# Router of a mixture-of-experts layer: exponentials from silu and tanh, two best experts by maxima, and the router's products split around the first block

## The chip, the cores and the metric

The kernel runs on all 8 cores of one Trainium2 chip. Each core computes two of the 16 sequences on its own, with no exchange between cores. The metric is device time in microseconds of the slowest core; the median of three runs of the kernel before is 170.1 us.

## The reference, cut to what matters

Six residual sublayers, each behind a layer norm: self-attention, hierarchical cross-attention, a mixture of experts, gated linear attention, a masked cross-attention, and a ternary linear layer. All of it is float32. The change is in the third:

```python
shared = silu(x @ shared_w_gate.T) * (x @ shared_w_up.T) @ shared_w_down.T
shared = shared * sigmoid(x @ shared_gate_w.T)
logits = x @ gate_w.T                                   # 16 experts
probs = softmax(logits)
rw, sel = top_k(probs, 2)
rw = rw / rw.sum(axis=-1, keepdims=True)
combine = zeros((N, 16)).at[arange(N)[:, None], sel].set(rw)
gu = einsum('nd,edf->nef', x, w_gate_up)
g, h = split(gu, 2, axis=-1)
h = silu(g) * h
expert_out = einsum('nef,efd,ne->nd', h, w_down, combine)
out = expert_out + shared
```

Here x is the normalised input with 256 features. Of equal logits, top_k takes the one with the lower index. The kernel runs every expert for every token and weighs the results with `combine`, zero for 14 of 16.

## The kernel before, in words

**Blocks.** The shared network has 704 hidden features, cut into NS = 6 blocks of 128 (the last has 64); the NE = 16 experts have 128 each. So the stage has NB = 22 blocks, and each works on both sequences, T = 2 times 128 tokens. `gate_up(b)` on TensorE multiplies the block's gate and up weights with x, `e_silu(b)` on ScalarE and `e_hidden(b)` on VectorE make the hidden rows, `plain_down(b)` (shared blocks and the last expert) or `down(b)` multiplies them with the down weights, and `e_add(b)` on VectorE adds to the residual.

**Halves.** Products of float32 are made as three products of a faster format, fp32r: a number is split into a high part (`ACT.Copy` into an fp32r tile) and a low part (the difference). So `gate_up(b)` needs the high and low part of its weights, `w_high(b)` on ScalarE (L690) and `w_low(b)` on GpSimd (L495), and those of x, `e_x_high(t)` on ScalarE (L703) and `e_x_low(t)` on VectorE (L1660). For b = 0 it runs weights high times x high, weights low times x high, and then weights high times x low, for each of gate and up; it waits for `e_xhigh` of both sequences at its start and for `e_xlow` of both before the first product with x low. `dn_high` and `dn_low` (L500) split the experts' down weights in the same way. The tiles of weights are three deep (NW = 3), so `w_high(b)` waits from b = 3 on until `gate_up(b - 3)` is done.

**The way into the stage.** For each sequence t: `x_out(t)` on TensorE, `x_add(t)` and `ln_stats(L_E,t)` on VectorE, `ln(L_E,t)` on GpSimd (a power, L415), `ln_apply(L_E,t)` on VectorE (L1515), `ln_T(L_E,t)` on TensorE (two transposes into PSUM, L963). From that PSUM bank ScalarE takes `e_x_high(t)` and, once VectorE has taken `e_x_low(t)`, `copy_T(L_E,t)` (L588), which writes xnT in full float32 for the router.

**The router.** On TensorE, behind six dummy products (`keep_warm(6)`, L956), two sequences of `product` (L949) with the 17 columns of `gwT` (16 experts and the shared gate) into bank 4. VectorE copies the logits (L1833), takes their maximum and subtracts it, and ScalarE makes the exponentials of the logits (L819) and of the negated shared gate (L817), both with the table of exp; then it loads the table of silu (L820). On VectorE the generator `route` is called once ahead of the loop, once behind each `e_hidden(b)` of the shared blocks, and once more in the last of them. It counts for each logit how many are greater, or equal with a lower index (L1731 to L1744, tiles of 16 x 16 columns for each sequence, with a constant of 256 columns called `tri16`), keeps those with a count below 2 (L1748), and normalises. `comb` is the tile that `e_add` reads; L1797 is `e_hidden`, L1809 `e_add`.

**Order.** Every engine's order is written out by hand; semaphores (`S["..."]`) tie the engines. TensorE is issued `gate_up(0)`, `gate_up(1)`, and then in the loop over b `gate_up(b + 2)` ahead of the down products of b (L1277 for plain ones, L1290 for split ones). A float32 product shows as two rows in a profile, an fp32r product as one. All loads are issued on the SP queue at the start, in one order, those of the gated attention a little later.

```python
def copy_T(layer, t):                                  # L584, ScalarE
    act.wait_ge(S["ln_T_ps"], nth(layer, t))
    if layer == L_E:
        act.wait_ge(S["e_xlow"], t + 1)
    act.activation(xnT[:, :, t, :], two(ln_ps(layer, t)), ACT.Copy).then_inc(S["ln_T"], 1)
```

## Time and profile before

| | us |
|---|---|
| median of three runs (169.53, 170.1, 171.54) | 170.1 |
| the profiled execution | 169.65 |
| span of its slowest core, core 0 (others 166.9 to 167.7) | 167.8 |
| TensorE busy | 158.9 |
| VectorE busy | 112.7 |
| ScalarE busy | 94.1 |
| GpSimd busy | 82.8 |

The profile is of one execution, on its slowest core. The span runs from that core's first instruction to its last; 1.85 us of the execution's time lie outside it. Busy time of TensorE is modelled, since its products overlap: a row's length is longer than its distance to the next. Times in rows count from the span's start.

### The profile page before, as it was taken

The page shows a single profiled execution, that of the slowest core. Times are in us where ns is not written, and L with a number is a line of the kernel's source. Part 1 is how long each engine was busy: PE and PEld are TensorE (multiplying, and loading weights), DVE is VectorE, ACT ScalarE, POOL GpSimd, SP SyncE. Part 2 cuts the span into 40 slices and gives each one's busy share as a digit, 9 for nine tenths or more (in the row PEclk, how much of TensorE's full clock was granted, in tenths as well). Part 3 has the DMA queues.
Part 4 walks back from the last instruction along what each step waited for, and adds up shares of the span by engine and source line. Part 5 has one row for each costly group of instructions (what it writes and reads, how often), then busy time and mean ns, then how long its engine had stood idle before and what let it go on. Part 6 is the DMA issues. An engine that isn't in the chain of part 4 may idle for free.

```text
span 167.8 us, 3363 instructions; the slowest of 8 cores (166.9 to 167.8 us)
## 1 busy us (share of the span) xinstructions
PE 158.9 (95%) x1128; PEld 140.0 (83%) x1128; DVE 112.7 (67%) x349; ACT 94.1 (56%) x243; POOL 82.8 (49%) x120
## 2 busy tenths in 40 slices
PE   7997999999999999979999999999998999999783
PEld 7986898885867999769998999999995859898553
...
GB/s 126 206 282 304 345 329 367 275 350 339 246 29 4 139 263 120 0 0 0 0 4 2 0 4 0 0 0 4 2 0 0 2 4 0 0 0 0 4 0 63
DMA packets 4240, 15.99 MB, mean 95 GB/s; under 512 B 992, under 2 KB 1408, under 8 KB 3200
## 3 DMA queue, kind: packets, MB, share of 16 engines
...
q8 instruction: 9, 0.15, 0.4%
...
## 4 chain that ended last, share of the span: by engine, by line
PE 72%; DMA 7%; DVE 7%; ACT 5%; POOL 3%; issue 3%; SPq 2%; DVEq 0%; ACTq 0%; POOLq 0%
PE PS L1262 19%; PE PS L949 15%; DMA on_chip_cols<-cols 7%; PE PS L1290 6%; PE PS L1139 5%; PE PS L1020 4%; PE PS L1277 4%; PE PS L1119 3%; PE PS L1097 3%; PE PS L1009 2%; PE PS L963 2%; PE PS L1369 2%; PE PS L1378 1%; ACT on_chip_work L649 1%; ACT on_chip_xnT L588 1%
## 5 line engine op out<-in xcount | busy, mean ns | idle before, releaser
L1262 PE MATMUL PS<-on_chip_halves 128*128 128x256 f32 x258 | 35.3, 287 | 0.0
L1262 PEld LDWEIGHTS PS<-on_chip_halves 128*128 128x128 f32 x258 | 32.7, 192 | 0.6 <-issue 0.3
L495 POOL TENSOR_TENSOR on_chip_halves<-on_chip_e_gu,on_chip_halves 128x512 fp32r<-128x512 f32 x16 | 22.0, 1375 | 4.9 <-ACT on_chip_halves L690 3.8
L415 POOL TENSOR_TENSOR on_chip_ln_rs<-on_chip_ln_varsb,on_chip_mhalf 128x1 f32<-128x1 f32 x12 | 6.7, 557 | 25.6 <-DVE on_chip_ln_varsb L1500 24.5
L588 ACT ACTIVATE on_chip_xnT<-PS 128x256 f32<-128x256 f32 x12 | 4.6, 384 | 21.1 <-PE PS L963 18.0
L1809 DVE SCALAR_TENSOR_TENSOR on_chip_X<-PS,on_chip_comb_sb,on_chip_X 128x256 f32<-128x256 f32 x34 | 15.0, 477 | 0.5 <-PE PS L1277 0.2
L1797 DVE TENSOR_TENSOR on_chip_work<-PS,on_chip_work 128x256 f32<-128x256 f32 (+1 forms) x22 | 9.3, 422 | 8.0 <-ACT on_chip_work L790 7.9
L1290 PE MATMUL PS<-on_chip_halves 128*128 128x256 f32 x90 | 13.1, 283 | 0.0
L790 ACT ACTIVATE on_chip_work<-PS 128x256 f32<-128x256 f32 (+1 forms) x22 | 8.4, 383 | 7.9 <-PE PS L1262 6.3
L1290 PEld LDWEIGHTS PS<-on_chip_halves 128*128 128x128 f32 x90 | 11.8, 192 | 0.0
L495 POOL TENSOR_TENSOR on_chip_halves<-on_chip_s_gu,on_chip_halves 128x512 fp32r<-128x512 f32 (+1 forms) x6 | 7.6, 1288 | 7.7 <-ACT on_chip_halves L690 7.7
L500 POOL TENSOR_TENSOR on_chip_halves<-on_chip_e_dn,on_chip_halves 128x256 fp32r<-128x256 f32 x15 | 11.1, 742 | 0.5 <-ACT on_chip_halves L699 0.5
L649 ACT ACTIVATE on_chip_work<-PS,on_chip_x_bias_sb 128x128 f32<-128x128 f32 x32 | 9.5, 424 | 2.7 <-DVE on_chip_x_bias_sb L1621 2.7
L1801 DVE TENSOR_TENSOR on_chip_halves<-on_chip_work,on_chip_halves 128x256 fp32r<-128x256 f32 x15 | 10.0, 667 | 0.5 <-ACT on_chip_halves L796 0.5
L667 ACT ACTIVATE on_chip_work<-PS 128x512 f32<-128x512 f32 (+1 forms) x16 | 8.8, 603 | 2.5 <-PE PS L1119 2.5
L1537 DVE CUSTOM_DVE_ANT_0 on_chip_work<-PS,on_chip_nA 128x128 f32<-128x128 f32 x32 | 7.2, 287 | 4.4 <-PE PS L1000 4.4
L488 POOL TENSOR_TENSOR on_chip_work<-on_chip_work,on_chip_mx 128x256 f32<-128x256 f32 (+1 forms) x16 | 8.0, 518 | 4.2 <-DVE on_chip_mx L1611 4.2
L690 ACT ACTIVATE on_chip_halves<-on_chip_e_gu 128x512 fp32r<-128x512 f32 x16 | 9.9, 618 | 0.0
L1604 DVE TENSOR_REDUCE on_chip_work<-PS 128x256 f32<-128x512 f32 x8 | 5.5, 686 | 5.0 <-PE PS L1097 4.8
L699 ACT ACTIVATE on_chip_halves<-on_chip_e_dn 128x256 fp32r<-128x256 f32 x15 | 6.2, 416 | 4.4 <-PE PS L1290 4.4
L1139 PE MATMUL PS<-on_chip_vx,on_chip_work 128*128 128x17 f32 x64 | 8.7, 249 | 0.0
L1020 PEld LDWEIGHTS PS<-on_chip_va,on_chip_work 128*128 128x128 f32 x64 | 7.6, 192 | 1.2 <-ACT on_chip_work L621 0.8
...
## 6 DMA issues: line engine op xcount, KB each, us to landing
...
```

The source lines that it names most:

```text
L495: gp.tensor_tensor(half_of(wgu_low[b % NW], b), gate_up_of(b), half_of(wgu_high[b % NW].bitcast(F32), b), ALU.subtract).then_inc(S["w_low" ...
L500: gp.tensor_tensor(wdn_low[:, e % NDN], e_dn[:, e, :], wdn_high.bitcast(F32)[:, e % NDN], ALU.subtract)\
L649: k = act.activation(scores_of(n, 0)[:, i, :], PS[:, S_BANK[n % 3], i * P:(i + 1) * P], ACT.Exp, bias=x_bias[:, n % 2, i:i + 1], scale=flo ...
L690: act.activation(half_of(wgu_high[b % NW], b), gate_up_of(b), ACT.Copy).then_inc(S["w_high"], 1)
L949: m = pe.matmul(ps, lhsT(c), rhs(c), start=(c == 0), stop=(c == chunks - 1))
L1020: m = pe.matmul(PS[:, own(t), h * VW:(h + n) * VW], pT[:, g, (h % 4) * P:(h % 4 + 1) * P], va[:, t, h:h + n, :].rearrange("p h d -> p (h d ...
L1139: k = pe.matmul(PS[:, bank, o:o + VW * max(1, 2 * level)], pT2[:, m % 4, i * P:(i + 1) * P], values, start=True, stop=True)
L1262: m = pe.matmul(ps, half_of(w[b % NW], b)[:, g, c, :], x[:, c, :, :].rearrange("p t k -> p (t k)"), start=(i == 0), stop=(i == len(steps) ...
L1290: m = pe.matmul(down_sum(b, t), h[:, b % NW, t * P:(t + 1) * P], w[:, e % NDN], start=(i == 0), stop=(i == len(halves) - 1))
L1797: dv.tensor_tensor(hh[0:n, b % NH, :], ups, sg[up, b % NU, :], ALU.mult).then_inc(S["hh"], 1)
L1801: dv.tensor_tensor(hh_low[:, b % NW, :], hh[:, b % NH, :], hh_high.bitcast(F32)[:, b % NW, :], ALU.subtract).then_inc(S["hh_low"], 1)
L1809: return dv.scalar_tensor_tensor(out=X[:, t], in0=ps, scalar=comb[:, t, w:w + 1], in1=X[:, t], op0=ALU.mult, op1=ALU.add)
```

## The change

Five things are edited, all in the third sublayer.

1. **TensorE.** A function `router(t)` makes one sequence's logits, into bank 3. `router(0)` stands in front of `ln_T(L_E,1)`, `router(1)` between `gate_up(0)` and `gate_up(1)`; `keep_warm(6)` becomes `keep_warm(2)`. `gate_up(3)`, which writes bank 3, waits for the logits' copy; the wait for `m_k` ahead of the router is gone.
2. **ScalarE.** The table of silu is loaded right behind `w_high(0)`. `w_high(1)` and `w_high(2)` come ahead of sequence 1, `copy_T(L_E,t)` no longer waits for `e_xlow`. The exponentials are made behind the second silu, by e^z = silu(z) / -silu(-z) with z shifted so that it is never above -1, and the sigmoid as (1 + tanh(v/2))/2, so that no other table is needed.
3. **VectorE.** `e_x_low(t)` now waits for `copy_T(L_E,t)`. `route` takes the maximum of 16 columns, among equal ones the lowest index (by a product with `first`, the numbers 16 to 1, and another maximum), masks it, and does the same again. All tiles are 32 columns wide (2 sequences of 16). Two reciprocal and product steps make the exponentials of ScalarE's two silus.
4. **GpSimd.** `w_low(1)` comes ahead of `ln(L_E,1)`; `w_low(2)` waits until `ln_apply(L_E,1)` has written.
5. **Constants.** `tri16` (256 columns) becomes `first` (16 columns).

```diff
 POOL  w_low(0)
       dn_low(0)
       ln(L_E,0)
+      w_low(1)
       ln(L_E,1)
-      w_low(1)
+      gp.wait_ge(S["ln_xn"], nth(L_E, 1))
       w_low(2)
...
 ACT   def copy_T(layer, t):
           act.wait_ge(S["ln_T_ps"], nth(layer, t))
-          if layer == L_E:
-
-              act.wait_ge(S["e_xlow"], t + 1)
...
       w_high(0)
+      act.preload_act_table_set("silu_and_others")
       x_ctxT(1)
...
-      act.wait_ge(S["logits"], 1)
-      act.activation(comb[:, :, NE:NE + 1], lg[:, :, NE:NE + 1], ACT.Exp, scale=-1.0).then_inc(S["exp_l"], 1)
-      act.wait_ge(S["shift_l"], 1)
-      act.activation(lg_exp[:, :, :], lg_exp[:, :, :], ACT.Exp).then_inc(S["exp_l"], 1)
-      act.preload_act_table_set("silu_and_others")
+      def exp_by_silu():
+          act.wait_ge(S["shift_l"], 1)
+          act.activation(comb[:, :, NE:NE + 1], lg[:, :, NE:NE + 1], ACT.Tanh, scale=0.5).then_inc(S["exp_l"], 1)
+          act.activation(lg_neg[:, :, :], lg_exp[:, :, :], ACT.Silu, scale=-1.0).then_inc(S["exp_l"], 1)
+          act.wait_ge(S["exp_l"], 2)
+          act.activation(lg_exp[:, :, :], lg_exp[:, :, :], ACT.Silu).then_inc(S["exp_l"], 1)
...
               if b + NW < NB:
                   w_high(b + NW)
+              if b == 1:
+                  exp_by_silu()
...
 PE    def router(t):
+          pe.wait_ge(S["ln_T"], nth(L_E, t))
+          pe.wait_ge(S["ld_router"], DMA)
+          product(PS[:, 3, t * (NE + 1):(t + 1) * (NE + 1)], lambda c: xnT[:, c, t, :], lambda c: gwT[:, c, :])\
+              .then_inc(S["r_ps"], 1)
...
       m_values()
+      router(0)
       ln_T(L_E,1)
-      keep_warm(6)
+      keep_warm(2)
...
+          elif b == 3:
+              pe.wait_ge(S["logits"], 1)
...
       gate_up(0)
+      router(1)
       gate_up(1)
...
 DVE   def e_x_low(t):
           dv.wait_ge(S["e_xhigh"], t + 1)
+          dv.wait_ge(S["ln_T"], nth(L_E, t))
...
       def route():
           dv.wait_ge(S["logits"], 1)
           dv.tensor_reduce(l1[:, :], lg[:, :, 0:NE], AX, ALU.max).then_inc(S["top1"], 1)
           dv.wait_ge(S["top1"], 1)
-          dv.tensor_tensor(lg_exp[:, :, :], lg[:, :, 0:NE], over(l1[:, :], 2, NE), ALU.subtract)
+          dv.scalar_tensor_tensor(out=lg_exp[:, :, :], in0=lg[:, :, 0:NE], scalar=1.0, in1=over(l1[:, :], 2, NE),
+                                  op0=ALU.subtract, op1=ALU.subtract).then_inc(S["shift_l"], 1)
+          dv.tensor_tensor(gap[:, :, :], lg[:, :, 0:NE], over(l1[:, :], 2, NE), ALU.subtract)
...
+          def lowest_index(n, chosen):
+              dv.tensor_reduce(k1[:, :], key[:, :, :], AX, ALU.max).then_inc(S["ranked"], 1)
+              dv.wait_ge(S["ranked"], n)
+              dv.tensor_tensor(chosen[:, :, :], key[:, :, :], over(k1[:, :], 2, NE), ALU.is_equal)
...
+          dv.scalar_tensor_tensor(out=key[:, :, :], in0=gap[:, :, :], scalar=0.0, in1=over(first, 1, T),
+                                  op0=ALU.is_ge, op1=ALU.mult).then_inc(S["ranked"], 1)
+          dv.wait_ge(S["ranked"], 2)
+          lowest_index(3, rank)
           yield
...
+          dv.tensor_tensor(rank[:, :, :], rank[:, :, :], second[:, :, :], ALU.add).then_inc(S["ranked"], 1)
           yield
+          dv.wait_ge(S["exp_l"], 3)
+          dv.reciprocal(lg_neg[:, :, :], lg_neg[:, :, :]).then_inc(S["selected"], 1)
+          dv.tensor_scalar(comb[:, :, NE:NE + 1], comb[:, :, NE:NE + 1], 0.5, 0.5, ALU.mult, ALU.add)
+          dv.wait_ge(S["selected"], 1)
+          dv.tensor_tensor(lg_exp[:, :, :], lg_exp[:, :, :], lg_neg[:, :, :], ALU.mult)
...
```

TensorE's queue from the first transpose of sequence 1 to the first block, before (L963 is `ln_T`, L956 the dummy products, gwT the router's weights, L1262 `gate_up`; in brackets the semaphores waited for):

```order
L963 MATMUL PS<-on_chip_const,on_chip_xn 128x128 [waits x_pT,ln_xn]
L963 MATMUL PS<-on_chip_const,on_chip_xn 128x128
L956 MATMUL PS<-on_chip_const 128x128 x6
L949 MATMUL PS<-on_chip_gwT,on_chip_xnT 128x17 [waits m_k,ld_router,ln_T]
L949 MATMUL PS<-on_chip_gwT,on_chip_xnT 128x17 x3
L1262 MATMUL PS<-on_chip_halves 128x256 [waits e_xhigh,w_low]
L1262 MATMUL PS<-on_chip_halves 128x256 x3
L1262 MATMUL PS<-on_chip_halves 128x256 [waits e_xlow]
L1262 MATMUL PS<-on_chip_halves 128x256 x5
L1262 MATMUL PS<-on_chip_halves 128x256 [waits e_xlow]
```

The same place of the changed kernel (L967 is `ln_T`, L960 the dummy products, L1275 `gate_up`):

```order
L953 MATMUL PS<-on_chip_gwT,on_chip_xnT 128x17 [waits ld_router,ln_T]
L953 MATMUL PS<-on_chip_gwT,on_chip_xnT 128x17
L967 MATMUL PS<-on_chip_const,on_chip_xn 128x128 [waits x_pT,ln_xn]
L967 MATMUL PS<-on_chip_const,on_chip_xn 128x128
L960 MATMUL PS<-on_chip_const 128x128 x2
L1275 MATMUL PS<-on_chip_halves 128x256 [waits e_xhigh,w_low]
L1275 MATMUL PS<-on_chip_halves 128x256 x3
L1275 MATMUL PS<-on_chip_halves 128x256 [waits e_xlow]
L1275 MATMUL PS<-on_chip_halves 128x256 x5
L1275 MATMUL PS<-on_chip_halves 128x256 [waits e_xlow]
L1275 MATMUL PS<-on_chip_halves 128x256
L953 MATMUL PS<-on_chip_gwT,on_chip_xnT 128x17 [waits ld_router,ln_T]
```

Half of the router now stands ahead of the transposes, four dummy products are gone, and the first block comes before the other half.

ScalarE's queue from `x_ctxT(1)` to the table load, before (L672 is `x_ctxT`, L703 `e_x_high`, L588 `copy_T`, L641 `m_k`, L690 `w_high`, L636 `m_vals`):

```order
L672 ACTIVATE on_chip_cxT<-PS 128x256 [waits x_cT_ps]
L703 ACTIVATE on_chip_halves<-PS 128x2x128 [waits ln_T_ps]
L588 ACTIVATE on_chip_xnT<-PS 128x2x128 [waits e_xlow,ln_T_ps]
L641 ACTIVATE on_chip_mkT<-PS,on_chip_cols 128x256 [waits m_k_ps]
L641 ACTIVATE on_chip_mkT<-PS,on_chip_cols 128x256
L703 ACTIVATE on_chip_halves<-PS 128x2x128 [waits ln_T_ps]
L588 ACTIVATE on_chip_xnT<-PS 128x2x128 [waits e_xlow,ln_T_ps]
L690 ACTIVATE on_chip_halves<-on_chip_s_gu 128x512 [waits x_done,ld_shared] x2
L636 ACTIVATE on_chip_m_v_sb<-PS 128x512 [waits m_v_ps]
L817 ACTIVATE on_chip_comb_sb<-on_chip_lg 128x2 [waits logits]
L819 ACTIVATE on_chip_lg_exp<-on_chip_lg_exp 128x32 [waits shift_l]
L820 ACT_TABLE_LOAD
```

The same place of the changed kernel, from the table load to the first silu (L670, L701, L586, L639, L688, L634 in the same roles, L789 `e_silu`):

```order
L771 ACT_TABLE_LOAD
L670 ACTIVATE on_chip_cxT<-PS 128x256 [waits x_cT_ps]
L701 ACTIVATE on_chip_halves<-PS 128x2x128 [waits ln_T_ps]
L688 ACTIVATE on_chip_halves<-on_chip_s_gu 128x512 [waits x_done,ld_shared]
L586 ACTIVATE on_chip_xnT<-PS 128x2x128 [waits ln_T_ps]
L688 ACTIVATE on_chip_halves<-on_chip_s_gu 128x512 [waits x_done,ld_shared]
L639 ACTIVATE on_chip_mkT<-PS,on_chip_cols 128x256 [waits m_k_ps]
L639 ACTIVATE on_chip_mkT<-PS,on_chip_cols 128x256
L634 ACTIVATE on_chip_m_v_sb<-PS 128x512 [waits m_v_ps]
L701 ACTIVATE on_chip_halves<-PS 128x2x128 [waits ln_T_ps]
L586 ACTIVATE on_chip_xnT<-PS 128x2x128 [waits ln_T_ps]
L789 ACTIVATE on_chip_work<-PS 128x256 [waits gu_ps]
```

The table load is 11 places further ahead, two splits of weights lie before sequence 1, and no operation waits for `e_xlow`.

GpSimd's queue there, before (L415 is `ln`, L495 `w_low`, L500 `dn_low`):

```order
L495 TENSOR_TENSOR on_chip_halves<-on_chip_s_gu,on_chip_halves 128x512 [waits w_high]
L500 TENSOR_TENSOR on_chip_halves<-on_chip_e_dn,on_chip_halves 128x256 [waits dn_high]
L415 TENSOR_TENSOR on_chip_ln_rs<-on_chip_ln_varsb,on_chip_mhalf 128x1 [waits ln_var] x2
L495 TENSOR_TENSOR on_chip_halves<-on_chip_s_gu,on_chip_halves 128x512 [waits w_high] x2
L500 TENSOR_TENSOR on_chip_halves<-on_chip_e_dn,on_chip_halves 128x256 [waits dn_high] x2
```

And in the changed kernel:

```order
L495 TENSOR_TENSOR on_chip_halves<-on_chip_s_gu,on_chip_halves 128x512 [waits w_high]
L500 TENSOR_TENSOR on_chip_halves<-on_chip_e_dn,on_chip_halves 128x256 [waits dn_high]
L415 TENSOR_TENSOR on_chip_ln_rs<-on_chip_ln_varsb,on_chip_mhalf 128x1 [waits ln_var]
L495 TENSOR_TENSOR on_chip_halves<-on_chip_s_gu,on_chip_halves 128x512 [waits w_high]
L415 TENSOR_TENSOR on_chip_ln_rs<-on_chip_ln_varsb,on_chip_mhalf 128x1 [waits ln_var]
L495 TENSOR_TENSOR on_chip_halves<-on_chip_s_gu,on_chip_halves 128x512 [waits w_high,ln_xn]
L500 TENSOR_TENSOR on_chip_halves<-on_chip_e_dn,on_chip_halves 128x256 [waits dn_high] x2
```

One `w_low` has moved between the two powers, and the next waits for the normalised sequence 1.

## Rows read from the trace of the kernel before

**Rows 1.** The page's busy times, all engines, with instruction counts
```profile
PE 158.9 (95%) x1128; PEld 140.0 (83%) x1128; DVE 112.7 (67%) x349; ACT 94.1 (56%) x243; POOL 82.8 (49%) x120
```

**Rows 2.** Timeline, TensorE, 66 to 93 us: start, length, engine, line, operation, count, idle
```profile
70.51 1.89 PE L949 MATMUL PS<-on_chip_mw,on_chip_ctxT 128*128 128x256 f32 x8
73.20 0.44 PE L963 MATMUL PS<-on_chip_const,on_chip_xn 128*128 128x128 f32 x2 [0.80 <-DVE on_chip_xn L1515]
73.47 1.50 PE L956 MATMUL PS<-on_chip_const 128*128 128x128 f32 x12
75.04 1.07 PE L949 MATMUL PS<-on_chip_gwT,on_chip_xnT 128*128 128x17 f32 x8
75.96 4.56 PE L1262 MATMUL PS<-on_chip_halves 128*128 128x256 f32 x36
80.36 1.03 PE L1277 MATMUL PS<-on_chip_s_dn,on_chip_work 128*128 128x256 f32 x4
81.03 1.78 PE L1262 MATMUL PS<-on_chip_halves 128*128 128x256 f32 x12
...
91.44 1.13 PE L1277 MATMUL PS<-on_chip_s_dn,on_chip_work 64*128 64x256 f32 x4
```

**Rows 3.** Busy by stretch: length, then PE PEld DVE ACT POOL, PEclk, DMA share, GB/s
```profile
73.00:76.00 3.00, 2.74 (x23) 2.55 (x23) 0.56 (x2) 2.38 (x7) 0.41 (x1) 1.00 0.00 0
76.00:81.00 5.00, 5.00 (x40) 4.93 (x41) 2.79 (x6) 4.63 (x12) 5.00 (x6) 1.00 0.00 0
81.00:90.00 9.00, 9.00 (x63) 8.54 (x62) 8.84 (x22) 5.08 (x13) 6.56 (x5) 1.00 0.01 2
...
100.00:110.00 10.00, 10.00 (x85) 10.00 (x84) 8.62 (x19) 7.50 (x19) 9.57 (x10) 1.00 0.01 2
```

**Rows 4.** Timeline, ScalarE, 66 to 95 us
```profile
69.11 0.38 ACT L672 ACTIVATE on_chip_cxT<-PS 128x256 f32<-128x256 f32 x1 [3.04 <-PE PS L1146]
69.60 0.38 ACT L703 ACTIVATE on_chip_halves<-PS 128x256 fp32r<-128x256 f32 x1
...
73.67 0.38 ACT L703 ACTIVATE on_chip_halves<-PS 128x256 fp32r<-128x256 f32 x1
74.61 0.38 ACT L588 ACTIVATE on_chip_xnT<-PS 128x256 f32<-128x256 f32 x1 [0.55 <-DVE on_chip_halves L1660]
...
77.20 1.28 ACT L820 ACT_TABLE_LOAD   x1
78.49 0.39 ACT L790 ACTIVATE on_chip_work<-PS 128x256 f32<-128x256 f32 x1
78.77 0.62 ACT L690 ACTIVATE on_chip_halves<-on_chip_s_gu 128x512 fp32r<-128x512 f32 x1
```

**Rows 5.** Timeline, VectorE, 66 to 95 us
```profile
74.09 0.42 DVE L1660 TENSOR_TENSOR on_chip_halves<-PS,on_chip_halves 128x256 fp32r<-128x256 f32 x1 [0.95 <-ACT on_chip_halves L703]
76.15 0.19 DVE L1833 COPY on_chip_lg<-PS 128x34 f32<-128x34 f32 x1 [1.63 <-PE PS L949]
...
78.91 0.42 DVE L1797 TENSOR_TENSOR on_chip_work<-PS,on_chip_work 128x256 f32<-128x256 f32 x1 [1.99 <-ACT on_chip_work L790]
...
79.73 1.51 DVE L1732 TENSOR_TENSOR on_chip_work<-on_chip_lg 128x256 f32<-128x256 f32 x1
...
88.36 0.83 DVE L1748 SCALAR_TENSOR_TENSOR on_chip_comb_sb<-on_chip_rank_sb,on_chip_lg_exp 128x32 f32<-128x32 f32 x1
```

**Rows 6.** Timeline, GpSimd, 66 to 95 us
```profile
72.14 0.55 POOL L415 TENSOR_TENSOR on_chip_ln_rs<-on_chip_ln_varsb,on_chip_mhalf 128x1 f32<-128x1 f32 x1 [3.52 <-DVE on_chip_ln_varsb L1500]
75.59 2.54 POOL L495 TENSOR_TENSOR on_chip_halves<-on_chip_s_gu,on_chip_halves 128x512 fp32r<-128x512 f32 x2 [2.89 <-ACT on_chip_halves L690]
78.08 1.44 POOL L500 TENSOR_TENSOR on_chip_halves<-on_chip_e_dn,on_chip_halves 128x256 fp32r<-128x256 f32 x2
...
86.14 3.01 POOL L495 TENSOR_TENSOR on_chip_halves<-on_chip_e_gu,on_chip_halves 128x512 fp32r<-128x512 f32 x2 [1.00 <-ACT on_chip_halves L690]
```

**Rows 7.** Timeline, TensorE, the first dummy products
```profile
1.06 5.49 PE L956 MATMUL PS<-on_chip_xq 128*128 128x128 f32 x24 [1.06 <-POOL on_chip_mhalf L428]
```

More of the change, by code:

```diff
@@ L58, in _lay @@
     return at
-N_CONST = _lay(CONST_AT, (("ident", P), ("means", 2 * P), ("trim", P), ("tri16", NE * NE), ("ones", P)))
+N_CONST = _lay(CONST_AT, (("ident", P), ("means", 2 * P), ("trim", P), ("first", NE), ("ones", P)))
 N_FIRST = CONST_AT["means"][0]
@@ L187, in build @@
         lg_exp = sb("lg_exp", [P, T, NE])
-        l1 = sb("l1", [P, T])
+        lg_neg = sb("lg_neg", [P, T, NE])
+        gap, key, second = (sb(n, [P, T, NE]) for n in ("gap", "key", "second"))
+        l1, k1 = sb("l1", [P, T]), sb("k1", [P, T])
         rank = sb("rank_sb", [P, T, NE])
@@ L234, in build @@
         hh = carve(work_2, 1024, NH, T * P)
-        cmp = carve(work_2, 7424, T, NE, NE)
-        cmq = carve(work_2, 7936, T, NE, NE)
         work = sb("work", [P, 12288])
@@ L1292, in down @@
                 m.then_inc(S["d_ps"], 1)
-            pe.wait_ge(S["ln_T"], nth(L_E, T - 1))
-            pe.wait_ge(S["ld_router"], DMA)
-            pe.wait_ge(S["m_k"], 1)
-            for t in range(T):
-                m = product(PS[:, 4, t * (NE + 1):(t + 1) * (NE + 1)], lambda c: xnT[:, c, t, :],
-                            lambda c: gwT[:, c, :])
-            m.then_inc(S["r_ps"], 1)
             gate_up(0)
+            router(1)
             gate_up(1)
@@ L1307, in _ @@
                 if b == NS:
-                    pe.wait_ge(S["logits"], 1)
                     pe.wait_ge(S["w_step"], 1)
@@ L1725, in route @@
                 dv.wait_ge(S["top1"], 1)
-                dv.tensor_tensor(lg_exp[:, :, :], lg[:, :, 0:NE], over(l1[:, :], 2, NE), ALU.subtract)\
-                    .then_inc(S["shift_l"], 1)
+                dv.scalar_tensor_tensor(out=lg_exp[:, :, :], in0=lg[:, :, 0:NE], scalar=1.0, in1=over(l1[:, :], 2, NE),
+                                        op0=ALU.subtract, op1=ALU.subtract).then_inc(S["shift_l"], 1)
+                dv.tensor_tensor(gap[:, :, :], lg[:, :, 0:NE], over(l1[:, :], 2, NE), ALU.subtract)\
+                    .then_inc(S["ranked"], 1)
@@ L1728, in route @@
                 yield
-                for t in range(T):
-                    li, lj = over(lg[:, t, 0:NE], 2, NE), over(lg[:, t, 0:NE], 1, NE)
-                    dv.tensor_tensor(cmp[:, t], lj, li, ALU.is_gt)
-                    dv.tensor_tensor(cmq[:, t], lj, li, ALU.is_equal).then_inc(S["ranked"], 1)
-                    yield
-                dv.wait_ge(S["ranked"], T)
-                for t in range(T):
-                    k = dv.tensor_tensor(cmq[:, t], cmq[:, t], tri16, ALU.mult)
-                k.then_inc(S["ranked"], 1)
@@ new lines, in route @@
+                dv.wait_ge(S["ranked"], 5)
+                dv.tensor_reduce(l1[:, :], gap[:, :, :], AX, ALU.max).then_inc(S["ranked"], 1)
+                dv.wait_ge(S["ranked"], 6)
+                dv.tensor_tensor(key[:, :, :], gap[:, :, :], over(l1[:, :], 2, NE), ALU.is_equal)\
+                    .then_inc(S["ranked"], 1)
+                yield
+                dv.wait_ge(S["ranked"], 7)
+                dv.tensor_tensor(key[:, :, :], key[:, :, :], over(first, 1, T), ALU.mult).then_inc(S["ranked"], 1)
@@ new lines, in route @@
+                dv.wait_ge(S["ranked"], 8)
+                lowest_index(9, second)
+                dv.wait_ge(S["ranked"], 10)
+                dv.tensor_tensor(rank[:, :, :], rank[:, :, :], second[:, :, :], ALU.add).then_inc(S["ranked"], 1)
+                yield
+                dv.wait_ge(S["exp_l"], 3)
+                dv.reciprocal(lg_neg[:, :, :], lg_neg[:, :, :]).then_inc(S["selected"], 1)
+                dv.tensor_scalar(comb[:, :, NE:NE + 1], comb[:, :, NE:NE + 1], 0.5, 0.5, ALU.mult, ALU.add)\
+                    .then_inc(S["comb"], 1)
@@ L1841, in _ @@
                 if b < NS:
-                    next(routing)
-                if b == NS - 1:
                     next(routing)
@@ L2032, in constants @@
         "trim": k >= p,
-        "tri16": np.broadcast_to((e[None, :] < e[:, None]).reshape(1, -1), (P, NE * NE)),
+        "first": np.broadcast_to((NE - e).reshape(1, -1), (P, NE)),
         "ones": np.ones((P, P)),
```

43 lines of the change are left out of this document (22 added, 21 removed).

## The prediction

> **What bounds the kernel now.** I read the page's busy times first: TensorE works 158.9 of 167.8 us, no other engine more than 112.7 [rows 1]. Busy is not yet binding, so next came TensorE's rows in order of time around the router, then busy time by stage. In the expert stage TensorE is at work without a break, 9.00 of 9.00 us from 81 and 10.00 of 10.00 from 100 [rows 2, 3]. So a microsecond taken off its queue ahead of that stage should come off the end, and one taken from VectorE or ScalarE is worth nothing unless TensorE waits for it. The place to look at is 72 to 78 us. There `ln_T(L_E,1)` starts at 73.20 after 0.80 idle, six dummy products (twelve rows) run from 73.47, the router's eight rows from 75.04, and the thirty-six rows of `gate_up(0)` to `gate_up(2)` from 75.96 without a gap until 80.36 [rows 2], 0.122 us a row. `gate_up(1)` therefore begins at 75.96 + 12 x 0.122 = 77.42. The router could not start earlier: it waits for xnT of sequence 1, which ScalarE copies at 74.61 for 0.38, to 74.99, and 0.05 later TensorE starts [rows 2, 4]. That copy itself waited for VectorE's x_low (74.09 for 0.42) [rows 5]. `x_high` of sequence 1, the only thing that the first product of `gate_up(0)` needs, is complete at 73.67 + 0.38 = 74.05 [rows 4], 1.9 us before that product.
>
> **The change on the path.** `router(0)` moves in front of `ln_T(L_E,1)`. The eight rows of `m_values` begin at 70.51 and TensorE then stands until 73.20, 0.80 idle behind the modelled end [rows 2]; half the router is 4 x (75.96 - 75.04)/8 = 0.46, so it fits in. Its xnT is ready: ScalarE's copy for sequence 0 no longer waits for x_low, and follows x_high (69.60 for 0.38) and one split of weights (0.62), so it ends near 70.9 [rows 4]. Four dummy products go, 8 x 0.11 = 0.9 us; the two left end by 73.9. Then:
> - first row of `gate_up(0)`: 74.05 + 0.05 = 74.10 (before 75.96).
> - four rows with x_high: to 74.59.
> - x_low now waits for the copy of xnT. Two ScalarE operations in a row start 0.28 apart (78.49 and 78.77) [rows 4], so that copy ends at 73.67 + 0.28 + 0.38 = 74.33; VectorE starts 0.04 later (74.05 to 74.09) and takes 0.42: 74.79; TensorE goes on at 74.84. A new wait of 0.25 us. Behind it stand everything else of TensorE; were the two ScalarE operations not overlapped it would be 0.35.
> - eight rows: to 75.82. `router(1)`: 0.46, to 76.28.
> - one more turn from plain f32 products back to fp32r. A block of 12 rows after a plain product lasts 1.78, where 11 x 0.12 + 0.28 would be 1.60: 0.18. The 36 rows behind the short router product last 4.56 against 35 x 0.12 + 0.28 = 4.48: 0.08 [rows 2]. The new turn follows the same short product, so I take 0.08, with 0.18 as the upper bound.
> `gate_up(1)` gets its start, in these terms, at 76.36 instead of 77.42: **1.06 us earlier**. From there TensorE's queue is as before.
>
> **Is the rest in time for it?** POOL: the low parts of weights 1 were made from 75.59; now ScalarE splits them at about 69.9 to 70.5, and POOL has them from 70.5 to 71.8, with `ln(L_E,1)` queued behind, which starts at 72.14 [rows 6]: 0.3 spare. If POOL took as long as its slowest such row (3.01 us for two, at least 1.5), it would end at 72.1: cost 0 to 0.1; I take 0. Weights 2 follow after `ln_xn`, 73.2 to 74.5, three us before they are needed. The table load (1.28) moves from 77.20, where the first silu had to wait for it until 78.49, into the 3.04 us in which ScalarE stood before 69.11 [rows 4]. On TensorE's path the old place cost nothing: there was no gap up to 80.36 [rows 2]. So silu, hidden rows and the next weights come up to 2 us earlier and only gain slack. I cost it at 0: a gain is excluded by the missing gap, a loss by the 3.04 us. Were that cover gone, 1.28 us would fall on the copy that starts at 69.11 and on all behind it.
>
> The exponentials become three short ScalarE operations behind the second silu, about 0.7 us, which delay silu(2) and the split of weights 5; both are wanted over 3 us later. The wait for `logits` in front of `gate_up(3)` protects the bank: the copy took place at 76.15 [rows 5] and comes at about 76.5, `gate_up(3)` at 80. Both: 0.
>
> VectorE: the nine operations from L1731 to L1748 go (up to 1.51 us each while POOL works), and the routing is now 20 short ones, which I take at 0.2 each by the copy of 34 columns, 0.19 [rows 5]. VectorE was nearly full there, 8.84 of 9.00 [rows 3], but TensorE did not wait for it, so a gain is excluded and I take 0; the loss that is possible is rival 1. The size of the constants shrinks by 120 KB; no wait of this stage is on a transfer: 0.
>
> **What the port may do to that zero.** L1748, 32 columns wide, takes 0.83 us from 88.36 and ends at 89.19, just behind POOL's two L495 that end at 89.15; the 256-wide L1732 takes 1.51 [rows 5, 6]. L1797, with one input from PSUM, takes 0.42 whether POOL works or not. So a small operation with both inputs on chip can stand until POOL's instruction ends, 1.3 us. The Trainium skill, "SBUF — State Buffer", section "Who interferes with whom", says just this: a VectorE instruction with two SBUF inputs and a GpSimd instruction that reads SBUF exclude each other, and the second stands still for the whole of the first. By that rule short operations are no cheaper than long ones, and the change makes them twelve instead of ten. This speaks against the change, and is the first rival.
>
> **Sum.** The profiled execution took 169.65 (span 167.8). 169.65 - 1.06 = 168.6. The median of the runs of before, 170.1, stands 0.45 above it, so a median may land between 168.6 and 169.0; I say 168.8.
>
> **Rivals.**
> 1. *POOL's lock makes VectorE late, and the kernel slower than before.* From the copy at 76.5 to the last plain product (91.44, now 90.4) [rows 2] VectorE has 13.9 us. Its own work: six L1797 at 0.42, 20 short at 0.2, copy, 0.67 for the ternary sum and 0.3 for its limits, 7.7. POOL is busy 5.00 + 6.56 in these stages [rows 3], of which two L495 (2.54) and two L500 (1.44) move ahead [rows 6]: 7.6. If VectorE stood still for all of it, 15.3 us are needed, 1.4 more than there are, TensorE waits that long for `hh`: 168.6 + 1.4 = 170.0. It decides once VectorE stands for over 6.2 us. Against it: the silu that starts 2 us sooner spreads POOL's work, reductions and L1797 aren't stopped, and each POOL instruction can be met only once. 8 in 100.
> 2. *The wait for x_low is longer*, or `ln(L_E,1)` comes late behind the weights: the reordering on ScalarE, VectorE and POOL takes back some of 1.06. With 0.35 for the wait, 0.18 for the turn, 0.15 at POOL and a third of the router's first half not hidden (0.15), 0.6 stays: 169.1 to 169.5. 20 in 100.
> 3. *More than the path*: VectorE's and ScalarE's relief shows elsewhere, or the runs fall low: 1.7 us or more, 168.3 and under. The full windows of TensorE speak against it; only variation between runs (169.53 to 171.54) speaks for it. 15 in 100.
> 4. *TensorE's clock falls for want of dummy products.* It was granted 1.00 (2.4 GHz) in all stretches of [rows 3], right behind the 0.80 idle too. The first dummy rows of the program stand 5.29/24 = 0.22 apart against 0.11 at 73.47 [rows 7]; if 36 rows went at twice 0.12, 4.3 us are added: 172. The new idle pieces are no longer than the old. 2 in 100.
> The forecast itself (0.8 to 1.3 us gained) has 55 in 100.
>
> **From these the numbers.** A measurement here tells about 1% (1.7 us) from no change. The forecast and rival 2 lie within it, as does rival 1; rival 3 and the top of the forecast are faster, rival 4 and the tail of 1 slower. Faster by over 1%: 0.17; within: 0.78; slower: 0.05. The range runs from 167.9 to 170.2: down to part of rival 3, up to the price of rival 1 with the median's offset.
>
> **What would show it.** In the changed trace four router rows stand before `ln_T(L_E,1)`; `gate_up(0)` starts 0.9 us after that transpose instead of 2.76, with one gap of about 0.25 on x_low inside; `gate_up(1)` starts 3.1 to 3.2 us after it instead of 4.2; TensorE stays full from there on, and the time from `gate_up(1)` to the end is as before. The table load lies before 69. Short VectorE operations with two on-chip inputs last 0.2 alone and up to 1.3 under POOL. I am wrong if TensorE shows a wait for `hh` or `w_low` between 76 and 92, if POOL's `ln(L_E,1)` slips, or if a gain in `gate_up(1)` is given back before the end.

## The result, and the profile after

The changed kernel takes 168.82 us (median of 20 runs), beside 170.19 for the kernel before in the same session. Of these, 5 after and 7 before had cores at a granted clock near 0.81 and took over 20 us longer, so the ratio leaves them out and is not that of the two medians, and where nearly all executions were so (e1 to e4, e9 to e12) only the distances on cores that kept 1.00 are read. The ratio is 0.9936, with a 95% interval of 0.9917 to 0.9955, so 1.09 us less (0.77 to 1.41). The spans of its eight cores are 166.0 to 167.0 us, before 166.9 to 167.8.

The page's busy line after, against [rows 1]:

```profile
PE 157.8 (94%) x1120; PEld 138.4 (83%) x1120; DVE 112.5 (67%) x353; ACT 94.3 (57%) x244; POOL 81.9 (49%) x120
```

TensorE's timeline of core 4 (start, duration, line, shape, count, in brackets the idle time before it), against [rows 2]:

```profile
70.48 1.89 PE L953 MATMUL PS<-on_chip_mw,on_chip_ctxT 128*128 128x256 f32 x8
72.20 0.51 PE L953 MATMUL PS<-on_chip_gwT,on_chip_xnT 128*128 128x17 f32 x4
73.16 0.44 PE L967 MATMUL PS<-on_chip_const,on_chip_xn 128*128 128x128 f32 x2 [0.44 <-DVE on_chip_xn L1520]
73.44 0.61 PE L960 MATMUL PS<-on_chip_const 128*128 128x128 f32 x4
74.16 1.94 PE L1275 MATMUL PS<-on_chip_halves 128*128 128x256 f32 x12
75.94 0.52 PE L953 MATMUL PS<-on_chip_gwT,on_chip_xnT 128*128 128x17 f32 x4
76.30 3.11 PE L1275 MATMUL PS<-on_chip_halves 128*128 128x256 f32 x24
79.25 1.03 PE L1290 MATMUL PS<-on_chip_s_dn,on_chip_work 128*128 128x256 f32 x4
79.92 1.78 PE L1275 MATMUL PS<-on_chip_halves 128*128 128x256 f32 x12
```

Four router rows stand at 72.20 in what was idle time, the transpose follows at 73.16, and `gate_up(1)` begins at 76.30: 3.14 behind the transpose, where it was 4.28. All distances below count from that transpose's first row (73.16 here, 73.20 in [rows 2]), since the work ahead of it varies by up to 1 us between cores in both kernels.

The stages of the same core, against [rows 3] (busy time and count of each engine, granted clock, DMA share, GB/s):

```profile
73.00:76.00 3.00, 2.71 (x20) 2.35 (x20) 0.53 (x2) 0.66 (x3) 2.66 (x3) 1.00 0.00 0
76.00:81.00 5.00, 5.00 (x41) 4.89 (x41) 4.30 (x13) 3.87 (x11) 2.94 (x3) 1.00 0.00 0
81.00:90.00 9.00, 9.00 (x65) 8.57 (x64) 6.80 (x20) 5.20 (x13) 4.25 (x4) 1.00 0.01 2
```

TensorE is full from 76 on; VectorE fell from 8.84 to 6.80 of the 9 us behind 81. Its rows, with `x_low` (L1666), the copy of the logits (L1857) and some of the short operations of the routing, against [rows 5], and GpSimd's against [rows 6]:

```profile
74.40 0.42 DVE L1666 TENSOR_TENSOR on_chip_halves<-PS,on_chip_halves 128x256 fp32r<-128x256 f32 x1 [1.29 <-ACT on_chip_xnT L586]
76.49 0.19 DVE L1857 COPY on_chip_lg<-PS 128x34 f32<-128x34 f32 x1 [1.67 <-PE PS L953]
77.48 0.98 DVE L1745 SCALAR_TENSOR_TENSOR on_chip_key<-on_chip_gap,on_chip_const 128x32 f32<-128x32 f32 x1
78.50 0.19 DVE L1739 TENSOR_REDUCE on_chip_k<-on_chip_key 128x2 f32<-128x32 f32 x1
82.97 1.06 DVE L1768 TENSOR_SCALAR on_chip_comb_sb<-on_chip_comb_sb 128x2 f32<-128x2 f32 x1
86.77 1.30 DVE L1784 TENSOR_TENSOR on_chip_comb_sb<-on_chip_comb_sb,on_chip_wsum 128x32 f32<-128x32 f32 x1
```

```profile
70.53 1.28 POOL L495 TENSOR_TENSOR on_chip_halves<-on_chip_s_gu,on_chip_halves 128x512 fp32r<-128x512 f32 x1 [1.96 <-ACT on_chip_halves L688]
72.11 0.55 POOL L415 TENSOR_TENSOR on_chip_ln_rs<-on_chip_ln_varsb,on_chip_mhalf 128x1 f32<-128x1 f32 x1 [0.30 <-DVE on_chip_ln_varsb L1505]
77.12 1.30 POOL L495 TENSOR_TENSOR on_chip_halves<-on_chip_s_gu,on_chip_halves 128x512 fp32r<-128x512 f32 x1 [1.27 <-ACT on_chip_halves L688]
```

L1745 ends at 78.46, just behind GpSimd's L495 (77.12 to 78.42): a 32-column operation stands until GpSimd is done, as foreseen. ScalarE's rows against [rows 4], the table load now ahead of a wait that was there anyway:

```profile
66.06 1.28 ACT L771 ACT_TABLE_LOAD   x1
69.07 0.38 ACT L670 ACTIVATE on_chip_cxT<-PS 128x256 f32<-128x256 f32 x1 [1.74 <-PE PS L1150]
...
73.64 0.38 ACT L701 ACTIVATE on_chip_halves<-PS 128x256 fp32r<-128x256 f32 x1 [0.63 <-PE PS L967]
73.92 0.38 ACT L586 ACTIVATE on_chip_xnT<-PS 128x256 f32<-128x256 f32 x1
```

**A loss far away.** The gain at `gate_up(3)` is 7.84 - 6.77 = 1.07 us on every core and stays so through two sublayers, up to the gated attention's squares at 145 us. The last instruction ends only 94.65 - 93.87 = 0.78 earlier (means of eight cores; 94.62 to 94.72 and 93.81 to 93.94). ScalarE's rows there, before (core 0), and below it after (core 4); L883 and L887 are the squares, the table rows around them left out:

```profile
146.15 0.38 ACT L883 ACTIVATE on_chip_work<-PS 128x256 f32<-128x256 f32 x1 [3.15 <-PE PS L1378]
147.12 0.38 ACT L883 ACTIVATE on_chip_work<-PS 128x256 f32<-128x256 f32 x1 [0.58 <-DVE on_chip_work L1923]
```

```profile
145.03 0.38 ACT L887 ACTIVATE on_chip_work<-PS 128x256 f32<-128x256 f32 x1 [3.15 <-PE PS L1383]
146.28 0.38 ACT L887 ACTIVATE on_chip_work<-PS 128x256 f32<-128x256 f32 x1 [0.86 <-DVE on_chip_work L1945]
```

The second square follows the first by 0.97 before and by 1.25 after: 0.28 more idle time, put down to VectorE, although VectorE's write is no later: it ends 0.87 behind the start of the first square in both. ScalarE's own wait for it is over, by the trace, 0.34 us before the square starts, 0.06 in the kernel before. TensorE's weight load for L1394 waits 0.3 for this square, and everything behind it is 0.28 late. No edit of the change is near: these are lines that it doesn't touch. Its place in ScalarE's list of instructions did move, from 317 to 316 (counted from 1 in the trace, with the waits that stand in it), as the change leaves ScalarE one instruction fewer in all. In the kernel before, place 316 is the wait for VectorE itself.

### The profile page after: what moved, and what is told of

The parts are those of the page before. It is cut to its first block, busy times and chain, and to the rows that moved or that the text cites. A ratio compares the mean times of both kernels' runs of the same rounds, so it can differ in the third digit from the quotient of the medians.

```text
span 167.0 us, 3354 instructions; the slowest of 8 cores (166.0 to 167.0 us)
## 1 busy us (share of the span) xinstructions
PE 157.8 (94%) x1120; PEld 138.4 (83%) x1120; DVE 112.5 (67%) x353; ACT 94.3 (57%) x244; POOL 81.9 (49%) x120
## 4 chain that ended last, share of the span: by engine, by line
PE 74%; DMA 7%; DVE 6%; ACT 4%; issue 3%; POOL 2%; SPq 2%; DVEq 0%; POOLq 0%; ACTq 0%
PE PS L1275 19%; PE PS L953 16%; DMA on_chip_cols<-cols 7%; PE PS L1303 6%; PE PS L1143 6%; PE PS L1024 4%; PE PS L1290 4%; PE PS L1123 3%; PE PS L1101 3%; PE PS L1013 2%; PE PS L967 2%; PE PS L1374 2%; ACT on_chip_work L647 1%; PE PS L1407 1%; PE PS L1066 1%
## 5 line engine op out<-in xcount | busy, mean ns | idle before, releaser
L1275 PE MATMUL PS<-on_chip_halves 128*128 128x256 f32 x258 | 35.8, 288 | 0.1
L1275 PEld LDWEIGHTS PS<-on_chip_halves 128*128 128x128 f32 x258 | 32.8, 191 | 1.1 <-POOL on_chip_halves L495 0.3
L495 POOL TENSOR_TENSOR on_chip_halves<-on_chip_e_gu,on_chip_halves 128x512 fp32r<-128x512 f32 x16 | 21.6, 1349 | 6.0 <-ACT on_chip_halves L688 5.1
L415 POOL TENSOR_TENSOR on_chip_ln_rs<-on_chip_ln_varsb,on_chip_mhalf 128x1 f32<-128x1 f32 x12 | 6.7, 557 | 21.9 <-DVE on_chip_ln_varsb L1505 20.8
L586 ACT ACTIVATE on_chip_xnT<-PS 128x256 f32<-128x256 f32 x12 | 4.6, 383 | 17.7 <-PE PS L967 17.7
L789 ACT ACTIVATE on_chip_work<-PS 128x256 f32<-128x256 f32 (+1 forms) x22 | 8.4, 383 | 10.6 <-PE PS L1275 9.0
L1303 PE MATMUL PS<-on_chip_halves 128*128 128x256 f32 x90 | 13.1, 283 | 0.0
L495 POOL TENSOR_TENSOR on_chip_halves<-on_chip_s_gu,on_chip_halves 128x512 fp32r<-128x512 f32 (+1 forms) x6 | 7.1, 1190 | 9.4 <-ACT on_chip_halves L688 8.9
L500 POOL TENSOR_TENSOR on_chip_halves<-on_chip_e_dn,on_chip_halves 128x256 fp32r<-128x256 f32 x15 | 11.1, 743 | 0.5 <-ACT on_chip_halves L697 0.5
L688 ACT ACTIVATE on_chip_halves<-on_chip_e_gu 128x512 fp32r<-128x512 f32 x16 | 9.9, 618 | 0.0
L1123 PE MATMUL PS<-on_chip_const,on_chip_work 128*128 128x128 f32 x56 | 8.3, 277 | 0.2 <-ACT on_chip_work L665 0.2
```

The source lines that it names most:

```text
L495: gp.tensor_tensor(half_of(wgu_low[b % NW], b), gate_up_of(b), half_of(wgu_high[b % NW].bitcast(F32), b), ALU.subtract).then_inc(S["w_low" ...
L500: gp.tensor_tensor(wdn_low[:, e % NDN], e_dn[:, e, :], wdn_high.bitcast(F32)[:, e % NDN], ALU.subtract)\
L688: act.activation(half_of(wgu_high[b % NW], b), gate_up_of(b), ACT.Copy).then_inc(S["w_high"], 1)
L1123: k = pe.transpose(PS[:, bank, i * P:(i + 1) * P], probs, ident)
L1275: m = pe.matmul(ps, half_of(w[b % NW], b)[:, g, c, :], x[:, c, :, :].rearrange("p t k -> p (t k)"), start=(i == 0), stop=(i == len(steps) ...
L1303: m = pe.matmul(down_sum(b, t), h[:, b % NW, t * P:(t + 1) * P], w[:, e % NDN], start=(i == 0), stop=(i == len(halves) - 1))
```

## The experiments

All distances are in us from the first row of `ln_T(L_E,1)`, on the cores whose number is in brackets; "squares" is the distance between the two squares. The labels are those of the edits below.

| kernel (cores read) | gate_up(0) | gate_up(1) | gate_up(3) | squares | end |
|---|---|---|---|---|---|
| before (8) | 2.76 | 4.28 | 7.84 | 0.96 | 94.62 to 94.72 |
| after (8) | 1.00 | 3.14 | 6.77 | 1.24 | 93.81 to 93.94 |
| e1, TensorE's old queue (2) | 2.43 | 3.94 | 7.50 | 1.24 | 94.55 |
| e2, the old ranking (4) | 1.00 | 3.14 | 6.77 | 1.24 | 94.21 to 94.25 |
| e4, one wait more (4) | 1.00 | 3.13 | 6.77 | 0.96 | 93.53 to 93.56 |
| e5, x_low first (6) | 1.00 | 2.88 | 6.51 | 1.24 | 93.54 to 93.62 |
| e6, no wait on GpSimd (3) | 1.00 | 3.14 | 6.77 | 1.24 | 93.84 to 93.97 |
| e7, before less a wait (4) | 2.70 | 4.22 | 7.77 | 1.24 | 94.82 to 94.86 |
| e8, table load late (4) | 1.00 | 3.13 | 6.77 | 1.24 | 93.80 to 93.82 |
| e9, e4 and e5 together (4) | 1.00 | 2.88 | 6.51 | 0.96 | 93.27 to 93.36 |
| e10, after again (6) | 1.00 | 3.14 | 6.77 | 1.24 | 93.83 to 94.03 |
| e11, no dummy products (4) | 1.00 | 3.13 | 6.77 | 1.25 | 93.81 to 94.04 |
| e12, e6 with dummies (4) | 1.00 | 3.14 | 6.77 | 1.25 | 93.81 to 93.84 |

**e1: TensorE's part undone.**

```diff
-            router(0)
             ln_T(L_E,1)
-            keep_warm(2)
+            keep_warm(6)
+            router(0)
+            router(1)
...
-            router(1)
```

> The changed kernel with TensorE's queue as before: six dummy products and both halves of the router ahead of the first block; ScalarE, VectorE and GpSimd as changed. Distances are counted from the first transpose of sequence 1, and were 4.28 us to gate_up(1) before and 3.14 after. Theory (the whole gain is TensorE's queue): dummy products end 1.6 us after that transpose, the router's eight rows take 0.92, gate_up(0) 1.5, so gate_up(1) stands at 4.0 to 4.1, and the time is within 0.3 us of the kernel before (169.8 to 170.2 where it has 170.1). Rival (the relief of VectorE and ScalarE is worth something): the time stays closer to the changed kernel, 169.4 or less, with the difference made behind gate_up(3).

`gate_up(1)` at 3.94, where 4.0 to 4.1 was expected: TensorE's order and its four dummy products less carry 0.80 of the 1.14 there, and 0.34 come from the earlier copy of xnT on ScalarE, without which this queue, where the whole router still stands ahead, would be at 4.28. So the theory that the whole gain is TensorE's queue missed by this 0.34. Nothing more was made behind `gate_up(3)`: from there to the end it is 87.05, and 87.10 in the kernel after.

**e2: the old ranking** (16x16 comparisons with `tri16`, as the minus lines of the change's diff, all else as after).

```diff
-                dv.scalar_tensor_tensor(out=key[:, :, :], in0=gap[:, :, :], scalar=0.0, in1=over(first, 1, T),
-                                        op0=ALU.is_ge, op1=ALU.mult).then_inc(S["ranked"], 1)
+                    dv.tensor_tensor(cmp[:, t], lj, li, ALU.is_gt)
+                    dv.tensor_tensor(cmq[:, t], lj, li, ALU.is_equal).then_inc(S["ranked"], 1)
```

> The changed kernel with the old ranking of 16 x 16 comparisons on VectorE, all else as changed. Theory A (VectorE is not on the path): no TensorE row moves, time equals the changed kernel within 0.1 us. Theory B (the old ranking had only 0.5 us to spare before plain products 2 and 3, and these now come 1.1 us earlier while the logits come 0.3 us later): TensorE waits for hh between 79 and 92 us for 0.3 to 1.0 us in all, and the time is that much longer. I hold B for the likelier.

Every distance up to the squares is that of the kernel after. So the new ranking is worth nothing up to there, and the theory that I had thought likelier then fell. The end was 0.37 later all the same, and all of it at VectorE's very last operation, far from the ranking; it is at place 444 of VectorE's list, more on it at e5. The two last additions (core 4) start 2.24 apart, and 1.89 in the kernel after:

```profile
161.95 0.48 DVE L1990 SCALAR_TENSOR_TENSOR on_chip_X<-PS,on_chip_ln_rs,on_chip_X 128x256 f32<-128x256 f32 x1 [0.46 <-PE PS L955]
164.19 0.48 DVE L1990 SCALAR_TENSOR_TENSOR on_chip_X<-PS,on_chip_ln_rs,on_chip_X 128x256 f32<-128x256 f32 x1 [1.75 <-PE PS L955]
```

**e4: one wait more on ScalarE**, on a semaphore that has long had its value (e3 is told with e5).

```diff
             act.preload_act_table_set("silu_and_others")
+            act.wait_ge(S["x_q"], 1)
```

> The changed kernel with one more instruction on ScalarE, a semaphore wait that is long met, while ScalarE stands idle at 67 us. In the changed kernel the squares of gated attention begin 0.32 us after their last semaphore, on every core, and 0.06 before the change; the square stands at place 316 of ScalarE's program after and 317 before. Theory (a stall tied to the place in the instruction stream): with it at 317 the stall is hidden in the wait for VectorE again, nothing moves up to 144 us, and the end comes 0.28 us earlier. Rival (a stall from what the neighbours do at that moment): no change.

Nothing moves up to the squares; there, with the square at place 317 again, the distance falls back to 0.96 and the end comes 0.3 earlier (93.53 to 93.56; core 7):

```profile
144.44 0.39 ACT L888 ACTIVATE on_chip_work<-PS 128x256 f32<-128x256 f32 x1 [3.15 <-PE PS L1384]
145.41 0.38 ACT L888 ACTIVATE on_chip_work<-PS 128x256 f32<-128x256 f32 x1 [0.58 <-DVE on_chip_work L1946]
```

**e7: the opposite, in the kernel before.** For sequence 1 of the third sublayer the wait for the transposes goes, which the wait for x_low includes; the square is then at place 316.

```diff
-                act.wait_ge(S["ln_T_ps"], nth(layer, t))
+                if layer != L_E or t == 0:
+                    act.wait_ge(S["ln_T_ps"], nth(layer, t))
```

> The kernel before with one wait on ScalarE less (one that is always met by then), so that the square of the gated attention stands at the same place, 316, of ScalarE's list as in the kernel after. If the 0.28 us given back at 145 us comes from the place in the list, the distance from the last silu stage to that square rises from 0.96 to 1.24 us here too, and the end comes 0.28 later than before, with everything up to the square unchanged. If it comes from what the change does to the work, nothing moves.

The stall appears in the kernel that never had it, with the same row pattern (core 0):

```profile
144.86 0.38 ACT L884 ACTIVATE on_chip_work<-PS 128x256 f32<-128x256 f32 x1 [3.15 <-PE PS L1379]
146.11 0.38 ACT L884 ACTIVATE on_chip_work<-PS 128x256 f32<-128x256 f32 x1 [0.86 <-DVE on_chip_work L1924]
```

From the first square to the end it took 21.93 instead of 21.66 us (core 0 of both). `gate_up(1)` came 0.06 earlier, a side effect of the edit. Its time, 171.32, can't be used for 0.28 us: in the traced execution the granted clock of cores 4 to 7 was 0.991 to 0.996.

**e3 and e5: x_low first.** For sequence 1, x_low no longer waits for the copy of xnT, and the copy waits for x_low, as before the change.

```diff
-                act.wait_ge(S["ln_T_ps"], nth(layer, t))
+                if layer == L_E and t:
+                    act.wait_ge(S["e_xlow"], t + 1)
+                else:
+                    act.wait_ge(S["ln_T_ps"], nth(layer, t))
...
-                dv.wait_ge(S["ln_T"], nth(L_E, t))
+                if t == 0:
+                    dv.wait_ge(S["ln_T"], nth(L_E, t))
```

> The changed kernel, but for sequence 1 VectorE makes x_low right behind x_high and ScalarE copies xnT after it, as before the change. Theory (the wait of 0.2 to 0.25 us inside gate_up(0) is the price of the new order): the wait goes, router(1) is still in time, gate_up(1) stands 2.9 us behind the transpose instead of 3.14, and the time falls by 0.2 us. Rival: another wait ends as late (weights or the router's xnT) and nothing moves.

At the lower clock of all of e3's cores `gate_up(1)` stands at 3.18 instead of 3.39. e5 is the same edit again:

> For sequence 1 the low part x_low is made before xnT again, as in the kernel before, with the rest of the change kept; so gate_up(0) needs no wait for x_low behind the copy of xnT. If the wait for x_low is what holds gate_up(0), gate_up(1) starts 2.85 to 2.95 us after the first row of ln_T(L_E,1) instead of 3.14, and everything up to the squares comes 0.2 to 0.3 us earlier; but xnT of sequence 1 then comes 0.46 later, and router(1) must still find it in time. If TensorE is held by router(1)'s xnT instead, gate_up(1) stays at 3.1 or later.

`gate_up(1)` at 2.88: the wait for x_low cost 0.26, and router(1) finds its xnT in time. The first block without the gap (core 0; after, it lasted 1.94):

```profile
73.71 1.67 PE L1278 MATMUL PS<-on_chip_halves 128*128 128x256 f32 x12
75.22 0.52 PE L956 MATMUL PS<-on_chip_gwT,on_chip_xnT 128*128 128x17 f32 x4
75.59 3.12 PE L1278 MATMUL PS<-on_chip_halves 128*128 128x256 f32 x24
```

The ratio to the kernel before is 0.9909 (0.9887 to 0.9931), 1.55 us. The edit takes one wait from VectorE, and so moves another of its instructions to place 444: the first of the two last additions. Between its met semaphore and its start there are 0.40 us, where there are 0.05 in the kernel after; there TensorE doesn't wait for it. In e2 the instruction at place 444 is the last addition of all, it too starts 0.40 behind its event, and the end waits for it. That is the 0.37 of e2.

**e6: GpSimd doesn't wait for ln_xn.**

```diff
             ln(L_E,1)
-            gp.wait_ge(S["ln_xn"], nth(L_E, 1))
             w_low(2)
```

> GpSimd's low parts of the weights 2 no longer wait for VectorE's ln_xn of sequence 1. If the wait guards VectorE against a GpSimd instruction that blocks it, the normalisation of sequence 1 (0.4 us in the kernel after) lasts up to 1.3, ln_T(L_E,1) and all behind it come 0.4 to 0.9 us later from the gating stage on. If that row on VectorE is not blocked, nothing moves.

The normalisation takes 1.34 instead of 0.41, on all eight cores. VectorE's row and GpSimd's of core 0:

```profile
71.64 1.34 DVE L1519 TENSOR_SCALAR on_chip_xn<-on_chip_X,on_chip_ln_mv,on_chip_ln_rs 128x256 f32<-128x256 f32 x1 [0.32 <-POOL on_chip_ln_rs L415]
```

```profile
71.57 1.26 POOL L495 TENSOR_TENSOR on_chip_halves<-on_chip_s_gu,on_chip_halves 128x512 fp32r<-128x512 f32 x1
```

GpSimd starts 0.07 before it and ends at 72.83; VectorE ends at 72.98. TensorE stands 1.37 ahead of `ln_T(L_E,1)` instead of 0.44: 0.93 us on the path. The ratio was 1.0089 (1.0055 to 1.0123), slower than the kernel before, which is more than 0.93 explains (that would leave it level). The rest is on cores whose clock fell behind that idle time, two of them in the traced execution (core 0):

```profile
73.04 0.44 PE L966 MATMUL PS<-on_chip_const,on_chip_xn 128*128 128x128 f32 x2 [1.37 <-DVE on_chip_xn L1519]
73.31 0.61 PE L959 MATMUL PS<-on_chip_const 128*128 128x128 f32 x4
74.04 2.79 PE L1274 MATMUL PS<-on_chip_halves 128*128 128x256 f32 x12
```

```profile
72.00:74.00 2.00, 0.89 (x6) 0.69 (x6) 0.98 (x1) 0.49 (x2) 2.00 (x3) 1.00 0.00 0
74.00:76.00 2.00, 1.96 (x10) 1.78 (x11) 0.42 (x1) 0.17 (x1) 0.25 (x1) 0.65 0.00 0
76.00:78.00 2.00, 2.00 (x11) 2.00 (x11) 0.40 (x3) 0.91 (x2) 0.15 (x1) 0.50 0.00 0
```

At a clock of 0.50 (1.2 GHz) the first block takes 2.79; `gate_up(3)` is at 9.72 on core 0 and 8.05 on core 7 instead of 6.77, 2.95 and 1.28 us lost. Core 1 had stood 1.38 and kept its clock, so the idle time alone doesn't decide it. In each of the other four executions that the ratio counts, one or two of cores 0 to 3 had a mean granted clock of 0.98 or 0.99 too, not always the same ones; in the eight executions of e5 and e8 and seven of the kernel before on this chip, none had less than 0.999. So the fall comes with this edit. The Trainium skill, "SBUF — State Buffer", section "Who interferes with whom", counts tensor_scalar among the VectorE operations that can block with GpSimd, and says that issue order decides which of the two stands; the 0.07 us by which L495 was first, and the 1.34, agree.

**e12: e6 with five dummy products** between `router(0)` and `ln_T(L_E,1)`.

```diff
             router(0)
+            keep_warm(5)
             ln_T(L_E,1)
```

> e6 (GpSimd doesn't wait for ln_xn) with five dummy products put between router(0) and ln_T(L_E,1); they compute nothing that the output needs. The normalisation stays blocked (1.34 us) and ln_T comes as late as in e6. If the two cores' fall of the clock in e6 came from the 1.37 us in which TensorE stood, no core falls here and gate_up(1) is 3.14 after ln_T on all eight, so that the median falls from 171.8 to about 169.8 (0.9 above the kernel after). If it came from something else, some cores again show 4.3 at gate_up(1).

None of the four cores that could be read in the trace fell, all have 3.13 or 3.14 with the normalisation still at 1.35, and the four cores near full clock in the other executions had 0.999 to 1.00. But most cores hadn't fallen in e6 either, and e12 ran on another chip, so this agrees with the theory and doesn't settle it. The time that was expected, 169.8, was not put to the test.

**e8: the table load at its old place** (the load of silu's table behind the copy of xnT of sequence 1, L822, not behind `w_high(0)`).

```diff
-            act.preload_act_table_set("silu_and_others")
...
+            act.preload_act_table_set("silu_and_others")
```

> The load of silu's table stands behind the copy of xnT of sequence 1 again, as in the kernel before, the rest as after. If TensorE's queue has no gap that waits for the hidden rows, nothing moves (gate_up(1) at 3.14, end within 0.1 of the kernel after). If the early load had given the first silu and the down products slack that they need, TensorE shows a wait for the hidden rows behind gate_up(1) and the end comes up to 1.3 us later.

Nothing moves; ratio 0.9938 (0.9922 to 0.9954), that of the kernel after.

**e11: no dummy products behind ln_T(L_E,1)** (`keep_warm(2)` becomes `keep_warm(0)`).

> The two dummy products (four rows) behind ln_T(L_E,1) are left out; they compute nothing that the output needs. If they only fill the wait for x_high, gate_up(0) still starts 1.00 after ln_T's first row and nothing moves. If they keep the clock up, the granted clock falls to 0.5 of full speed from the first block on, on some or all cores, as it did on two cores in e6 where TensorE stood 1.37 us ahead of this transpose: 1.1 us or more is then lost on those cores.

Nothing moves, and no core that could be read in the trace lost its clock at that place. In two of the other four executions, of which there is no trace, one core had a mean of 0.99, but a core of the kernel before had 0.98 on this chip too.

**e9 and e10: both repairs, and the kernel after beside it.** e9 holds the edits of e4 and of e5.

> x_low of sequence 1 ahead of the copy of xnT (as in e5) and one met wait more on ScalarE (as in e4), together. If the two causes are separate they add: gate_up(1) starts 2.88 us after the first row of ln_T(L_E,1), the square of the gated attention follows its neighbour by 0.96, and the end comes 93.27 after that row, against 93.81 to 93.93 in the kernel after and 94.62 to 94.71 before; about 0.6 us faster than the kernel after, 1.4 than before. If the place in the list is only a proxy for a moment in time, the stall returns elsewhere and the end stays at 93.54 or later.

> The changed kernel itself, beside e9 on the same chip: the same distances as in its first profile (1.00, 3.14, 6.77, and 93.81 to 93.93 to the end).

They add: 2.88 at `gate_up(1)`, 0.96 at the squares, 93.27 to 93.36 at the end, against 93.83 to 94.03 in e10 (93.81 to 93.93 was expected there). e9 is the fastest of all by distance, 1.3 us ahead of the kernel before and 0.6 ahead of the changed one. In time e9 is at 0.9938 (0.9914 to 0.9963) of the kernel before, by three executions of each; e10 can't be set beside it, so that e9 is faster than the changed kernel rests on the distances.

## Why the prediction came out so

The median, 168.82, is the 168.8 that was said, but not by steps that were all right, and that the two agree to 0.02 is luck.

- **Bound and place.** That TensorE's queue sets the time, and that relief of VectorE and ScalarE is worth nothing where TensorE doesn't wait for it, holds: e2 and e8, which take the new ranking and the early table load back, leave the distances at 3.14 and 6.77.
- **The sum at `gate_up(3)`**: 1.06 forecast, 1.07 measured, the turn to fp32r included, which shows between `gate_up(1)` and `gate_up(3)`: 3.63 instead of 3.56, 0.07 for 0.08. At `gate_up(1)` itself the gain is 1.14. Two terms are off by a tenth and cancel by chance: the first block starts 1.00 behind the transpose, not 0.90 (x_high's copy ends at 74.02, TensorE starts 0.14 later, where I took 0.05), and router(1) takes 0.36 (75.94 to 76.30), not 0.46.
- **The new wait for x_low**: 0.25 forecast, 0.26 by e5. It was avoidable: x_low first is faster and router(1) doesn't notice.
- **GpSimd's and ScalarE's reordering**: w_low(1) at 70.53 to 71.81 (70.5 to 71.8 said), `ln(L_E,1)` at 72.11, the table load ahead of 69. The share of ScalarE's earlier copy of xnT, 0.34 of the gain by e1, was inside the sum and not priced by itself.
- **"The time from gate_up(1) to the end is as before"**: this step failed, and with it came the prediction's own last sign of being wrong, a gain that is given back before the end. 0.28 us are given back at the squares, 70 us later, by ScalarE's place 316. e4 takes the stall away in the changed kernel, e7 puts it into the kernel before. So the traces' gain is 0.78, not 1.06; the measured 1.09 (0.77 to 1.41) holds both and can't tell them apart. The 0.2 that I added for where the median lies among the runs went in the same direction as this loss, for another reason, and so hid it.
- **Rival 1** (VectorE locked by GpSimd until TensorE waits for `hh`): the mechanism is there, short operations of 0.98, 1.06 and 1.30 us where 0.18 and 0.19 are their time alone, but VectorE still stood idle for 2.2 of the 9 us behind 81 and TensorE never waited. The change's own wait on `ln_xn`, on which the prediction put no price, is what keeps this lock off the path: 0.93 us by e6, which was slower than the kernel before.
- **Rival 4** (the clock): it did not happen in the changed kernel, nor on the four cores of e11 that could be read in its trace, without the dummy products. It did in e6.
